# A fused decoder layer: the counting instruction between a wait and its operation left out on VectorE, SyncE and GpSimd

## The edit

`settle` and its semaphore are removed, with all calls of it. Waits, operations and the order of both stay.

```diff
-        def settle(eng):
-            eng.sem_inc(waits_passed, 1)
...
             def load_x(b):
                 if b >= 2:
                     sp.wait_ge(done["att"], b - 1)
-                settle(sp)
                 if b >= 2:
                     sp.wait_ge(done["x_cas"], b - 1)
-                settle(sp)
                 sp.dma_start(xT[b % 2][:, :, :], x_T[b]).then_inc(x_in[b % 2], 16)
...
             def store(t):
                 sp.wait_ge(done["out"], t + 1)
-                settle(sp)
                 sp.dma_start(out...[t * ROWS:(t + 1) * ROWS, :], out_sb[t % 2][:, :])
...
                 if n == 0:
                     sp.wait_ge(done["k_lo0"], b + 1)
-                    settle(sp)
                     sp.wait_ge(done["k_lo1"], b + 1)
-                    settle(sp)
...
             def var1(b):
                 pool.wait_ge(done["mom1"], b + 1)
-                settle(pool)
...
             def head(b, n):
                 dve.wait_ge(scores_ready, HEADS * b + n + 1)
                 ...
-                settle(dve)
                 h = HEAD_ORDER[n]
                 nc.vector.tensor_tensor_reduce(...).then_inc(max_ready, 1)
...
             def top_p(t):
                 dve.wait_ge(done["gate_p"], t + 1)
-                settle(dve)
                 nc.vector.max(top_probs[:, :], gate_probs[:, :]).then_inc(done["top_p"], 1)
```

More of the change, by code:

```diff
@@ L288, in decoder_layer @@
         setup_dve, setup_pe = sem("setup_dve"), sem("setup_pe")
-        setup_pool, waits_passed = sem("setup_pool"), sem("waits_passed")
+        setup_pool = sem("setup_pool")
         last_ones = sem("last_ones")
```

## What the kernel has to compute

```python
scores = x @ x.T / 16; probs = softmax(scores)             # self attention without weights
sparse = where(probs < 0.01, 0, probs); sparse /= sparse.sum(-1) + 1e-9
x1 = layernorm(x + sparse @ x + 0.01 * (sum of probs below 0.01) @ W.T)

q, k, v = x1 @ Wq + bq, ctx @ Wk + bk, ctx @ Wv + bv        # ctx: 375 x 256; 16 heads of 16
p = softmax(where(mask, -1e15, q @ k.T / 4))                # 112 x 375 a head
x2 = layernorm(x1 + (p @ v) @ Wo + bo)

gates = softmax(x2 @ Wr), top 2 of 8 experts                # each token
out = layernorm(x2 + sum of gate_e * (x2 @ Wi[e]) @ Wout[e])
```

## Baseline

| | |
|---|---|
| time, median of three runs | 757.7 us (757.27 to 758.52) |
| profiled execution: span from first to last instruction (no time of its own is given for it) | 754.8 us |
| TensorE matmul busy (PE) | 727.4 us, 96% |
| TensorE weight load busy (PEld, overlaps PE) | 653.9 us, 87% |
| VectorE busy (DVE) | 665.6 us, 88% |
| ScalarE busy (ACT) | 589.5 us, 78% |
| GpSimd busy (POOL) | 213.1 us, 28% |
| chain of waits that ended last | PE 82%, DVE 8%, issue 3%, DMA 2%, SyncE's queue 2% |
| mean granted TensorE clock | 0.991 |

### One profiled run, no edit

One profiled execution on the slowest core, in us unless ns is written; L12 is line 12 of the kernel. 1 busy time (PEld: TensorE's weight loads), 2 busy tenths in 40 slices (PEclk: granted clock), 3 DMA queues, 4 the chain that ended last, 5 costly groups with the idle time before them and its releaser, 6 DMA issues.

```text
span 754.8 us, 22312 instructions
## 1 busy us (share of the span) xinstructions
PE 727.4 (96%) x7250; PEld 653.9 (87%) x7250; DVE 665.6 (88%) x2608; ACT 589.5 (78%) x1435; POOL 213.1 (28%) x384
## 2 busy tenths in 40 slices
PE   5889999999999999999999999999999999999996
PEld 4769889999989989999899889999999989889874
DVE  4588889999999889999999989999999988998986
ACT  3269988888888898888898898888888898778730
POOL 3242332133333222333321233333213333241001
PEclk8999999999999999999999999999999999999999
DMA  8865664555555465555545566555555556544200
GB/s 259 232 166 145 190 152 128 150 153 151 157 147 146 134 175 151 156 147 151 153 137 144 147 173 160 153 135 161 142 138 155 152 166 165 140 132 138 49 17 27
DMA packets 75668, 110.91 MB, mean 147 GB/s; under 512 B 14224, under 2 KB 59168, under 8 KB 75552
## 3 DMA queue, kind: packets, MB, share of 16 engines
q1 hardware_dynamic: 75552, 109.49, 53.6%
HBM read 50.23 MB, written 18.35 MB: 91 GB/s over the span
## 4 chain that ended last, share of the span: by engine, by line
PE 82%; DVE 8%; issue 3%; DMA 2%; SPq 2%; ACT 1%; POOL 0%; DVEq 0%; POOLq 0%; ACTq 0%
PE psum L1670 19%; PE psum L1444 11%; PE psum L1478 9%; PE psum L1462 9%; PE psum L1537 4%; PE psum L1549 4%; PE psum L1524 4%; PE psum L1619 3%; PE psum L1582 3%; PE psum L1560 2%; PE psum L1571 2%; DVE scores_left L975 2%; DMA k_stack<-k_hi 2%; PE psum L1499 2%; PE psum L1600 2%
## 5 line engine op out<-in xcount | busy, mean ns | idle before, releaser
L975 DVE CUSTOM_DVE_ANT_0 scores_left<-psum,mask_add 112x375 f32<-112x375 f32 x512 | 271.1, 543 | 26.7 <-PE psum L1444 13.8
L653 ACT ACTIVATE probsT<-psum 125x448 f32<-125x448 f32 x384 | 201.9, 537 | 18.9 <-PE psum L1462 15.3
L638 ACT ACTIVATE psum<-mask_u 125x448 f32<-125x448 uint8 x372 | 198.3, 541 | 3.7
L1444 PE MATMUL psum<-k_stack,q_stack 96*112 96x376 f32 x512 | 183.4, 365 | 4.1 <-DMA k_stack<-k_hi 2.0
L1462 PE MATMUL psum<-q_stack,k_stack 97*125 97x224 f32 x768 | 148.7, 280 | 1.8 <-ACT psum L638 1.1
L1462 PEld LDWEIGHTS psum<-q_stack,k_stack 97*125 97x125 f32 x768 | 135.5, 189 | 12.5 <-ACT psum L638 2.3
L1213 DVE SCALAR_TENSOR_TENSOR late<-psum,gate,late 128x256 f32<-128x256 f32 x224 | 107.7, 481 | 12.6 <-PE psum L1670 6.5
L596 POOL TENSOR_TENSOR ctx_lo<-ctx_sb,ctx_hi 128x188 fp32r<-128x188 f32 x128 | 71.3, 588 | 122.8 <-DVE nmax L975 77.7
L1444 PEld LDWEIGHTS psum<-k_stack,q_stack 96*112 96x112 f32 x512 | 89.4, 177 | 15.3 <-issue 6.7
L1670 PE MATMUL psum<-we_hi,x_hi 128*128 128x512 f32 x224 | 91.1, 407 | 0.6 <-DVE gate_nmax L1156 0.6
L1670 PE MATMUL psum<-we_hi,x_lo 128*128 128x512 f32 x224 | 88.5, 395 | 0.0
(11 more groups left out here) (169 smaller groups left out, 1620.9 us busy)
## 6 DMA issues: line engine op xcount, KB each, us to landing
k_stack<-k_hi SPq DMA_DIRECT2D x256, 94.0 KB, 2.5
q_stack<-q_scratch SPq DMA_DIRECT2D x96, 224.0 KB, 3.6
ctx_sb<-in_context_T SPq DMA_DIRECT2D x32, 376.0 KB, 3.7
k_stack<-k_lo SPq DMA_DIRECT2D x128, 94.0 KB, 2.5
q_scratch<-q_hi SPq DMA_DIRECT2D x32, 224.0 KB, 2.1
q_scratch<-q_lo SPq DMA_DIRECT2D x32, 224.0 KB, 2.0
xT<-in_x_T SPq DMA_DIRECT2D x32, 112.0 KB, 2.4
x_sb<-in_x SPq DMA_DIRECT2D x32, 112.0 KB, 3.0
```

The lines of the kernel that those rows point to most:

```text
L638: nc.scalar.activation(psum[0:KP, ST_BANKS[i % 2], 0:4 * TOK].rearrange("p (h q) -> p h q", h=4), mask_u8[b % MASKS][:, KEYS + t * TOK:KEY ...
L653: nc.scalar.activation(probsT[:, place, i % KT, :], psum[0:KP, ST_BANKS[i % 2], 0:4 * TOK], ACT.Exp, scale=-1.0).then_inc(probs_ready, 1)
L975: nc.vector.tensor_tensor_reduce(scores_left[:, n % 2, :], psum[0:TOK, S_BANKS[n % 2], 0:KEYS], mask_add[b % 2][:, :], 1.0, 3.0e38, ALU.ad ...
L1444: nc.tensor.matmul(psum[0:TOK, S_BANKS[n % 2], 0:KEYS_EVEN], q_stack[s][0:96, pair, odd, c, :], k_stack[s][0:96, pair, c, :], start=True, ...
```

## Measured

The edit saved 1.0% of the run time.

Six runs of each kernel: 750.12 us after (748.68 to 751.71) against 758.11 us before (757.27 to 762.53). The ratio is 0.9898, with a 95% interval of 0.9873 to 0.9922. The profiled execution of the kernel after took 750.71 us, its span is 748.9 us (754.8 before), and it has 21,146 instructions (22,312 before).

What follows compares the result with a forecast made beforehand. The prediction took TensorE to bound the kernel wherever the change is repeated often; 0.3 + 0.35 + 0.14 + 0.2 = 1.0 us off 757.7 gave 756.7 us, range 755.4 to 758.0 (8 times in 10).

Steps and rivals of the forecast that it cites:

- It costs about 0.05 to 0.07 us.: Where small steps wait for one another at the end: the price of one counting instruction, 0.05 to 0.07 us.
- I put that part at 0.3 us: Middle stretch, 60 to 690 us: the part of TensorE's 4.55 us idle time that would be saved, 0.3 us.
- All that VectorE, SyncE and GpSimd can give back there is a part of the 4.55 us in which TensorE is idle.: From 60 to 690 us: TensorE's busy 625.45 us stay, so any gain must come from its 4.55 us idle.
- About 0.35 us: On the last tile: six counting instructions one after another, gate_max to the last store, together cost about 0.35 us.
- 0.14 us: At the start: SyncE passes two counting instructions before its first transfer, 0.02 + 0.05 us each, so 0.14 us.
- the 0.2 us of the steps up to the first head: Before the first head: some four more counting instructions, for first moments and first stacked keys, worth 0.2 us.
- An operation that now carries the wait itself starts later: At the heads: 0.05 us later each, one in eight delaying TensorE, adding 3.2 us; slower by over 0.2%: 0.08.

## Afterwards

### Why the prediction was wrong

The prediction was 756.7 us with a range down to 755.4, a gain of 1.0 us, with most of the chance on a difference of less than 0.2%. Measured were 750.1 against 758.1 us, a gain of 1.0% (ratio 0.9898, 0.9873 to 0.9922).

**The main cause** is the hand-over from a wait to the operation behind it on VectorE. In the kernel before, the counting instruction takes the wait, and a head that waited starts only 146 ns or more after that instruction. In the kernel after, the operation carries the wait. A head that waits for its scores starts 37 ns instead of 190 ns after the end of its product, and TensorE waits less for VectorE: its weight loads stood idle for 0.9 instead of 1.9 us until a head's maxima freed a bank, and for 1.1 instead of 2.7 us until the normalised result of attention was there, which VectorE makes between heads and small steps. The runs show the cause; their gains "at equal clock" are what is left after each run's time is moved to one granted clock. With the instruction left out in the 512 heads alone the kernel took 753.4 us against 756.3 (ratio 0.9962, 0.9939 to 0.9984), 3.2 us less at equal clock. With the same instruction kept in the heads, but ahead of the wait, they started 37 to 38 ns behind their products too, and the time was 3.0 us shorter at equal clock. With the instruction left out in VectorE's small steps alone (the layer norms' moments, the gate's maximum and its top two) the gain was 2.6 us at equal clock (ratio 0.9963, 0.9936 to 0.9989). Heads and small steps together are 5.8 of the 7.2 us that the whole change gave at equal clock; both figures have an error of about half a microsecond, and the heads ran on another chip than the other two. Left out on SyncE alone, where over 400 instructions fell away, it gave 0.5 us at equal clock (ratio 0.9983, 0.9964 to 1.0003).

The Trainium skill, "Perfetto Trace Analysis", section "DVE / Act Engine Instruction (TENSOR_ADD, Activation, etc)", says that an instruction is decoded and pushed into a wait queue, sits there until its semaphores are satisfied, and that the engine begins to prefetch its data before the start that the profiler reports. By that page an operation that has its own wait is decoded before the wait ends; that one behind another instruction's wait is not decoded yet is a reading of it. The 37 and 190 ns agree with it; no run here looked into the stages themselves.

Point by point:

- *"It costs about 0.05 to 0.07 us."* This step failed first. It was the price of one counting instruction: the gap ahead of top_p (0.09 us of issue) less the gap ahead of an expert step (0.04), plus 0.02. But an expert step has a separate wait ahead of it as well: it stands in the chain as a piece of VectorE's sequencer, and its whole gap is 0.09 us, where that ahead of top_p came down to 0.02. So both sides of the comparison held an instruction ahead of the operation. Measured: the gap ahead of top_p fell by 0.107 us each (3.9 to 0.9 us over 28), ahead of gate_max by 0.15 us (5.1 to 0.9 over 28), and a waiting head starts 0.15 us sooner.

- *"I put that part at 0.3 us"*, for the 630 us in the middle. This term was the largest miss. Over the same products, from the 651st to the 6,881st, the kernel after needs 602.9 us where the kernel before needed 607.0: 4.06 us. The argument was that a VectorE which is 91% busy takes the saved time up as longer waits for scores. Some of it does go there: with the instruction kept in the heads alone, the idle time ahead of the heads rose from 26.7 to 38.6 us. But 206 of 512 heads had been late and VectorE's small steps too, and VectorE passed this on to TensorE where a product waited for a bank or for a result made behind them. One trace of each kernel does not size this to the tenth: a single transfer that landed late cost other traces 1.0 to 1.3 us.

- *"All that VectorE, SyncE and GpSimd can give back there is a part of the 4.55 us in which TensorE is idle."* TensorE's busy time was read as work that stays. It did not stay: over the same products it fell by 2.50 us, and the idle time by only 1.57. A score product is recorded with about 0.33 us or more, while two products in a row can start 0.17 us apart, so a delay that is shorter than the overlap is counted as busy. The Trainium skill, "Perfetto Trace Analysis", section "Tensor Engine Instruction (MATMUL, LD_WEIGHTS)", says that a matmul's end in the profile is an estimate and not observed. The fall in busy time of unchanged products agrees with a busy time that is not all work.

- *"About 0.35 us"* at the end, for six instructions. The place was right and the size half. From the start of the product that turns the last x2 to the end of the program it is 14.92 us instead of 15.58, so 0.66 us (0.15 up to the last product and 0.51 behind it). Another 0.75 us was won between the 6,881st product and that one, for which the prediction had no term.

- *"0.14 us"* at the start, for two instructions on SyncE, holds: the first transfer is issued at 0.72 us instead of 0.86. What it and the 0.2 us of the steps up to the first head are worth later is not settled. The first score product started at 35.9 us before and between 35.2 and 36.4 us in the seven other traces, so the scatter is larger than the two terms.

- *"An operation that now carries the wait itself starts later"*, the way to about 760 us, had the sign reversed. The operation that carries its wait starts sooner.

Left open: GpSimd's part, at most some tenths of a microsecond by difference, was not run alone. How the 4.06 us in the middle divide between the heads and the small steps is known only roughly (one trace each, with the instruction left out in one of them alone, shows 2.15 and 1.99 us). Of the 8.0 us between the medians the two traces hold 5.9.

### What to carry to other kernels

Let the operation carry its wait. In this kernel an instruction between the two cost VectorE 0.11 to 0.15 us each time the wait was the last thing to come, and nothing that is seen when it stood ahead of the wait. Price a gap against one that is surely free of the same thing, and look in the chain of waits for sequencer pieces on both sides. Idle time of TensorE is no upper bound for a gain: where products overlap in the records, short stalls are inside the busy time, and the start times of the same product in two traces show them.

### What the runs showed of the hardware

Executions of one kernel differ by more than the parts that were measured here, and the granted clock goes with it. In five of the eight traces TensorE was at its lower level, 1.2 GHz, for 6.8 us within the last 40 us and before its last product; in the 7 us ahead of that it was busy for 87 to 89%. In three, the kernel before among them, it was not, though there it was busy all the time from 720 to 727 us. The same stretches of the kernel before and of the kernel with the instruction in the heads alone (columns as in the stretches above; the clock is the third number from the end):

```profile
720.00:727.00 7.00, 7.00 (x82) 5.95 (x80) 6.71 (x17) 2.11 (x6) 0.78 (x2) 1.00 0.00 1
727.00:735.00 8.00, 6.43 (x77) 5.19 (x77) 6.44 (x26) 3.48 (x9) 0.77 (x2) 1.00 0.13 37
```

```profile
720.00:727.00 7.00, 6.80 (x81) 5.65 (x79) 6.27 (x16) 2.77 (x6) 0.79 (x2) 1.00 0.01 2
727.00:735.00 8.00, 6.62 (x65) 5.38 (x66) 5.25 (x22) 2.43 (x7) 0.80 (x2) 0.62 0.13 37
```

From the 6,881st to the 7,211th product the first took 31.9 us and the second 34.1, although the second has the cheaper steps. At half the clock, work of 6.8 us gets up to 3.4 us longer, an estimate, and that is as much as either part of the change brought (3.2 us the heads, 3.7 us the rest). Over 35 runs of one kernel the clock lay between 0.984 and 0.996 and the time between 753.7 and 760.3 us. A change of some tenths of a per cent in such a kernel needs many runs, and the clock of each beside its time.
